# Two tables of tiles in a routed-expert kernel: twelve pairs of tiles placed from the counts of four chunks

## The chip, the cores and the metric

One core of one Trainium2 chip runs the whole program. The metric is the device time of one execution in microseconds (us). The engines are named as in the profile: PE (TensorE matmul), PEld (TensorE weight load), DVE (VectorE), ACT (ScalarE), POOL (GpSimd) and SP (SyncE, which here only starts DMAs). A difference of 0.5% is about what a measurement of this kernel can tell from none.

## The reference

Sixteen sequences of 256 tokens with 128 features pass through an RWKV-like block and then through a layer of eight experts. In short:

```python
xn = _ln(x, ln1_g, ln1_b); xp = _shift(xn)
k, v = mix(xn, xp, mix_k) @ Wk, mix(xn, xp, mix_v) @ Wv
r = sigmoid(mix(xn, xp, mix_r) @ Wr)
x = x + r * _wkv(k, v, time_decay, time_first) @ Wo     # a / b, two scans over the 256 tokens
yn = _ln(x, ln2_g, ln2_b); yp = _shift(yn)
x = x + sigmoid(yn @ Wfr) * (square(relu((0.5 * yn + 0.5 * yp) @ Wfk)) @ Wfv)
# then, on a layer norm of the residual stream
scores = einsum('btd,ed->bte', x, gate_w)
topk_scores, topk_idx = top_k(scores, 2); topk_probs = softmax(topk_scores)
hidden = silu(x @ w12[e, :256].T) * (x @ w12[e, 256:].T)      # for the two chosen experts e
y = sum of topk_probs * (hidden @ w3[e].T)
```

All arithmetic is float32. Each of the 4096 tokens goes to two of eight experts, so there are 8192 rows of expert work.

## The kernel before, in words

The program is written by hand, one block of code per engine, with semaphores between them. It has two parts.

**The token part.** The tokens are cut into eight chunks of 512 (four tiles of 128). Each engine runs a list of steps with lags (`pipeline`, L199): in turn i it executes the steps in the order of its list, each on chunk i minus its lag. DVE's list is `place` (lag 4), `ln3` (3), `last_ln1` (2), `label` (4), `wkv_sums` (0), `ln3_apply` (3), `ln2` (1), `invert` (0), `pick` (3), `gated_ffn` (2), `receptance` (0). Turns 5 to 7 stand in a hardware loop (`Fori`) on each engine, the others are written out. The statistics of the first layer norm (`ln1`) are made in groups of chunks: chunk 0, chunk 1, chunks 2 to 4 in a DVE loop, and, within turn 2 (`last_ln1`), chunks 5 to 7 in another DVE loop. `pick` chooses the two experts of each token, PE's `ranks` counts the tokens before each one with the same expert, and `place` adds them to `seen`, the running count per expert. `dispatch` on POOL writes each token's row (128 features, the number of its result row, its probability) with eight indirect DMAs per chunk into `rows_d`, a DRAM area with one region per expert. SP's `keep` copies each finished chunk of the residual back to `x_all`.

**The table.** When chunk 7 has been counted, PE sums `seen` over the partitions (L778). From these counts DVE computes in a chain of small instructions (L1021 to L1051) how many 128-row tiles each expert has, and for each of 72 slots the first row in `rows_d` (`slot_row`) and the first column of its expert's weights (`slot_w`). The first two slots of each pair come with a flag that tells whether the pair needs rows of the last chunk. SP and ACT each fill the rest of four experts' last tiles (`fill_pads`, L239). PE meanwhile runs four products that nobody reads (`warm_up`), as it does with three others in `turn_m` of the last chunk.

**The expert part.** The 72 slots are handled as 36 pairs (`rounds`, L218), in a loop of six pairs a pass. For pair q: SP loads its rows with two DMAs into `xg` (six buffers; pair q waits for the result of pair q-6, `yo_ready`); PE transposes them (L791), ACT copies the transpose (L611) and ahead of that the weights of the two slots (L620); PE computes the up product into `p_up` (two buffers, L801); ACT takes the tanh (L605); DVE makes `gate_h` and `hid` (L1058, L1062); PE computes the down product (L813); DVE copies the row numbers to `result_row` (L1069) and multiplies with the probability into `yo` (L1073); POOL scatters the pair with two indirect DMAs into `res_d` (L443). PE's order is: transposes of pair q+1, up product of q, down product of q-1. At the end SP waits until the scatters of the lower experts have landed and loads eight chunks of lower results, then eight of higher ones (L310); DVE and POOL add them and ACT stores.

Of the kernel before, what the change touches and what calls it, by code (L numbers as in the profile page):

```python
# [41 lines left out]
EARLY = 3  # L42
# [3 lines left out]
def build(nc, x_in, w_in, v_in, experts_in, out):  # L46
    ctx = ExitStack()
    with ctx:
# [59 lines left out]
        total = sb("total", [P, E]); total_i = sb("total_i", [P, E], I32)  # L108
        ntile_i = sb("ntile_i", [P, E], I32); ntile = sb("ntile", [P, E]); cum = sb("cum", [P, E])
        ones_e = sb("ones_e", [P, E]); slot_no = sb("slot_no", [P, SLOTS])  # L110
        past = sb("past", [P, SLOTS, E]); past_tiles = sb("past_tiles", [P, SLOTS, E])
        slot_e = sb("slot_e", [P, SLOTS]); slot_first = sb("slot_first", [P, SLOTS])
        slot_row = sb("slot_row", [P, SLOTS], I32); slot_w = sb("slot_w", [P, SLOTS], I32)
        pair_slot = sb("pair_slot", [P, BUFS, PAIRS // BUFS]); used = sb("used", [P, TOPK, BUFS, PAIRS // BUFS])
        pair_end = sb("pair_end", [P, EARLY]); is_late = sb("is_late", [P, EARLY])
        late_wait = sb("late_wait", [P, EARLY], I32)
# [9 lines left out]
        result_row = [sb(f"result_row{n}", [P, 2], U32) for n in range(BUFS)]  # L126
        o_all = sb("o_all", [P, TOPK, TILES, D])
# [20 lines left out]
        dispatched idle_filled pad_filled last_dispatched late_rows late_wait_ready  # L148
        total_done total_int table_steps table_w table_row table_used
        z1_wait_taken y1_wait_taken experts_in  # L150
        xg_T xgT_ready up_done tanh_ready gate_h_ready hid_ready down_done
        yo_ready""".split() + [f"o_in{k}_{c}" for k in range(TOPK) for c in range(CHUNKS)]\
            + ["lower_added", "lower_added_pool", "higher_added"]
        names += [f"{n}{b}" for n in ("xg_loaded", "scattered") for b in range(BUFS)]
        S = {n: sem(n) for n in names}
# [11 lines left out]
        def after_dispatched(eng, c):  # L167

            if not is_last(c):
                after(eng, "dispatched", 16 * TPC * TOPK * c)  # L170
# [26 lines left out]
        def pipeline(eng, steps):  # L197

            lags = [lag for _, lag in steps]
            first, last = min(lags), CHUNKS - 1 + max(lags)
            lo, hi = max(lags) + 1, CHUNKS - 1 + min(lags)

            def turn(i):
                for step, lag in steps:
                    if not isinstance(i, int) or 0 <= i - lag < CHUNKS:
# [9 lines left out]
        def rounds(eng, steps, first_round):  # L217

            lags = [lag for _, lag in steps]
            last_round = (PAIRS - 1 + min(lags) - (BUFS - 1)) // BUFS

            def turn(r, u):
                for step, lag in steps:
                    if not isinstance(r, int) or 0 <= r * BUFS + u - lag < PAIRS:
                        off, place = divmod(u - lag, BUFS)
                        step(r * BUFS + (u - lag), r + off, place)

            for i in range(min(lags), first_round * BUFS):  # L230
                turn(i // BUFS, i % BUFS)
            with eng.Fori(first_round, last_round + 1) as r:
                for u in range(BUFS):
                    turn(r, u)
            for i in range((last_round + 1) * BUFS, PAIRS + max(lags)):
                turn(i // BUFS, i % BUFS)
# [18 lines left out]
        def _(sp):  # L255
# [9 lines left out]
            pipeline(sp, [(keep, 0)])  # L265
# [18 lines left out]
            sp.wait_ge(S["table_row"], 1)  # L284

            def load(q, r, u):

                first_row = first_rows(q)
                if isinstance(q, int) and q < EARLY:

# [823 lines left out]
```

## Time and profile before

| what | value |
|---|---|
| three runs | 345.4, 346.33, 346.85 us; median 346.33 us |
| the profiled execution | 345.16 us, of which the span is 343.1 us |
| busy share of the span | PE 77%, DVE 73%, POOL 62%, ACT 58% |
| granted TensorE clock, mean | 0.928 |
| chain that ended last | issue 30%, DVE 26%, POOL 20%, DMA 5%, PE 3% |
| PE, busy tenths in 40 slices | 0588599998969879676839534899999999999600 |
| DVE, the same | 3079998999799997998825448166666666666784 |
| PE clock, the same | 9999899999989999996998955999999999999955 |

A slice is 8.6 us. The last row but two is to be read from the left: the token part runs to about slice 24, the table is the dip behind it, and then PE's digits stand at 9 until the last scatters. In the rows, a number in square brackets is the idle time of the engine just before the instruction and what ended it.

### The profile page before, as it was taken

The numbers are of one execution on the slowest core, as the hardware profiler recorded it, in microseconds if no ns is written. First come the engines' busy times: TensorE is split into PE (matmuls) and PEld (weight loads), VectorE is DVE, ScalarE is ACT, GpSimd is POOL, SyncE is SP. The second block draws the span as 40 slices with busy tenths as digits, with TensorE's granted clock in tenths as the row PEclk, the third lists the DMA queues.
The fourth block names the chain that finished last, engine by engine and source line by source line (L and its number), as shares of the span: only waits on it lengthen the run. The fifth ranks groups of instructions, "written<-read, shape, count | busy, mean of one in ns | idle before, by whom it ended". The sixth has DMA issues, their size and how long they took to land.

```text
span 343.1 us, 6748 instructions
## 1 busy us (share of the span) xinstructions
PE 265.0 (77%) x1697; PEld 206.3 (60%) x1698; DVE 248.9 (73%) x790; ACT 197.3 (58%) x413; POOL 213.8 (62%) x227
## 2 busy tenths in 40 slices
PE   0588599998969879676839534899999999999600
PEld 0234266675737547464636332699999999999600
DVE  3079998999799997998825448166666666666784
ACT  2547478787857668565536213367777776766100
POOL 5224456357858878587687677346666666666690
PEclk9999899999989999996998955999999999999955
DMA  7920000001100111011011214433333333333686
GB/s 262 447 65 2 0 0 2 31 4 46 48 31 31 38 48 39 32 39 54 26 39 54 70 40 118 93 88 91 94 93 90 92 87 88 86 95 107 232 262 228
DMA packets 22405, 29.07 MB, mean 85 GB/s; under 512 B 4317, under 2 KB 15583, under 8 KB 22128
## 3 DMA queue, kind: packets, MB, share of 16 engines
q1 hardware_dynamic: 14832, 13.45, 13.7%
q0 software_dynamic: 4352, 8.47, 7.6%
q10 hardware_dynamic: 3200, 6.90, 5.5%
q8 instruction: 9, 0.15, 0.2%
q14 instruction: 12, 0.10, 0.1%
HBM read 15.09 MB, written 12.14 MB: 79 GB/s over the span
## 4 chain that ended last, share of the span: by engine, by line
issue 30%; DVE 26%; POOL 20%; DMA 5%; PE 3%; SPq 1%; DVEq 1%; POOLq 1%; ACT 1%
POOL res_d L443 11%; POOL rows_d L418 5%; DVE st L827 4%; DVE rden L888 2%; DVE den L878 2%; DVE num L882 2%; DVE xm L932 2%; DVE mv L834 2%; DMA o_all<-res_d 2%; DMA res_d<-yo,result_row 2%; POOL rs L367 2%; POOL gated L382 1%; DMA rows_d<-rows,pos 1%; DVE ekv L877 1%; DVE x L902 1%
## 5 line engine op out<-in xcount | busy, mean ns | idle before, releaser
L443 POOL DMA_INDIRECT res_d<-yo,result_row x72 | 71.2, 988 | 39.1 <-issue 29.6
L418 POOL DMA_INDIRECT rows_d<-rows,pos x64 | 66.3, 1037 | 22.6 <-issue 22.0
L801 PE MATMUL p_up<-xgT,w_up 128*128 128x128 f32 x576 | 70.2, 275 | 0.0
L801 PEld LDWEIGHTS p_up<-xgT,w_up 128*128 128x128 f32 x576 | 67.2, 192 | 0.0
L1058 DVE SCALAR_TENSOR_TENSOR gate_h<-th,p_up 128x512 f32<-128x512 f32 x36 | 24.7, 687 | 38.5 <-ACT th L605 38.5
L620 ACT ACTIVATE w_up<-w_exp 128x512 f32 x72 | 41.3, 622 | 10.7 <-issue 10.2
L716 PE MATMUL p_up<-ysum,w_sb 128*128 128x512 f32 x64 | 34.7, 650 | 4.5 <-POOL ysum L397 4.5
L605 ACT ACTIVATE th<-p_up 128x512 f32<-128x512 f32 x36 | 21.5, 597 | 27.6 <-PE p_up L801 27.6
L728 PEld LDWEIGHTS p_f<-wfv_half,kk 128*128 128x128 f32 x256 | 30.9, 192 | 4.7 <-issue 4.3
L728 PE MATMUL p_f<-wfv_half,kk 128*128 128x128 f32 x256 | 32.0, 277 | 0.0
L888 DVE RECIPROCAL rden<-den 128x512 f32<-128x512 f32 x8 | 26.7, 3343 | 0.0
L1062 DVE TENSOR_TENSOR hid<-gate_h,p_up 128x512 f32<-128x512 f32 x36 | 24.7, 686 | 1.6
L561 ACT ACTIVATE hr<-p_up 128x512 f32<-128x512 f32 x32 | 18.8, 586 | 10.1 <-PE p_up L716 10.1
L350 POOL TENSOR_TENSOR rs<-var,neg_half 128x8 f32<-128x8 f32 (+1 forms) x4 | 11.6, 2912 | 20.4 <-DVE var L849 20.4
L675 PE MATMUL p_up<-xn,w_mix 128*128 128x512 f32 x32 | 19.3, 689 | 3.3 <-ACT xn L489 3.3
L567 ACT ACTIVATE kk<-hr 128x512 f32<-128x512 f32 x32 | 20.2, 630 | 1.0
L813 PE MATMUL p_f<-w_exp,hid 128*128 x144 | 19.1, 276 | 1.3 <-DVE hid L1062 1.3
L716 PEld LDWEIGHTS p_up<-ysum,w_sb 128*128 128x128 f32 x64 | 11.7, 205 | 13.5 <-issue 8.0
L813 PE MATMUL p_r<-w_exp,hid 128*128 x144 | 19.1, 276 | 0.2 <-DVE hid L1062 0.2
L895 DVE TENSOR_TENSOR rw<-gated,rden 128x512 f32<-128x512 f32 x8 | 15.3, 1911 | 4.7 <-POOL gated L382 4.5
L813 PEld LDWEIGHTS p_f<-w_exp,hid 128*128 128x128 f32 x144 | 17.5, 192 | 1.5 <-issue 1.5
L647 PE MATMUL p_f<-w_sb,ident 128*128 128x512 f32 x10 | 7.8, 934 | 13.7 <-DMA w_sb<-weights 9.7
(153 smaller groups left out, 548.2 us busy)
## 6 DMA issues: line engine op xcount, KB each, us to landing
xg<-rows_d SPq DMA_DIRECT2D x72, 65.0 KB, 1.9
o_all<-res_d SPq DMA_DIRECT2D x16, 256.0 KB, 4.7
w_exp<-experts ACTq DMA_DIRECT2D x1, 3072.0 KB, 17.0
x_all<-x SPq DMA_DIRECT2D x10, 256.0 KB, 2.3
out<-x_all ACTq DMA_DIRECT2D x8, 256.0 KB, 2.4
x_all<-x SPq DMA_DIRECT2D x1, 1536.0 KB, 15.7
res_d<-yo,result_row POOLq DMA_INDIRECT x72
rows_d<-rows,pos POOLq DMA_INDIRECT x64, 2.4
```

The costliest lines, as they stand in the source:

```text
L418: pool.indirect_dma_start(out=rows_d[:, :], out_offset=bass.IndirectOffsetOnAxis(ap=row, axis=0), in_=rows_of[is_last(c)][:, t, k, :], in_ ...
L443: pool.indirect_dma_start(out=res_d[:, :], out_offset=bass.IndirectOffsetOnAxis(ap=row, axis=0), in_=yo[u][:, n, :], in_offset=None, bound ...
L567: act.activation(kk[:, f, :], hr[:, f, :], ACT.Square).then_inc(S["kk_ready"], 1)
L605: act.activation(th[:, :, :], p_up[u % 2][:, :, 0:H], ACT.Tanh, scale=0.5).then_inc(S["tanh_ready"], 1)
L620: act.activation(w_up[u % 2][:, n, :], w_exp[:, bass.ds(first_col, 2 * H)], ACT.Copy)
L716: pe.matmul(p_h[f % 2][:, :], W("Wfk")[:, f * P:(f + 1) * P], ysum[:, :, :].rearrange("p b l -> p (b l)"), start=True, stop=True)\
L728: mm = pe.matmul(p_f[:, t * P:(t + 1) * P], kk[:, f, t * P:(t + 1) * P], wfv_half[:, f * P:(f + 1) * P], start=(f == 0 and t == 0), stop=( ...
L801: mm = pe.matmul(p_up[u % 2][:, n, h * P:(h + 1) * P], w_up[u % 2][:, n, h * P:(h + 1) * P], xgT[u % 2][:, n, :], start=True, stop=True)
L813: mm = pe.matmul((p_r, p_f)[u % 2][:, n * D:(n + 1) * D], hid[u % 2][:, n, j, :], w_exp[:, bass.ds(first_col[n] + (2 * H + j * D), D)], st ...
L888: dve.reciprocal(rden[:, :], den[:, :]).then_inc(S["rden_ready"], 1)
L1058: dve.scalar_tensor_tensor(out=gate_h[:, :, :], in0=th[:, :, :], scalar=1.0, in1=p_up[u % 2][:, :, 0:H], op0=ALU.add, op1=ALU.mult).then_i ...
L1062: dve.tensor_tensor(hid[u % 2][:, :, :, :].rearrange("p n j m -> p n (j m)"), gate_h[:, :, :], p_up[u % 2][:, :, H:2 * H], ALU.mult).then_ ...
```

## The change

The rows of the first four chunks make 32 tiles' worth of work before the last four are known. The change builds a first table from the counts of chunks 0 to 3 (`early_table`, in DVE's turn 7, between `gated_ffn` and `receptance`), which holds full tiles only and fills 24 slots, that is, twelve pairs. PE sums the counts for it in its turn 8 (`count_early`) into the bank of `p_k`. The second table (`late_table`, the last step of DVE's list) spreads what is left over 48 slots; what it must know of the first one is computed by `early_shares` in turn 10, behind `label`. The twelve early pairs lead the expert part, which still begins behind the last chunk on PE, ACT, DVE and POOL. Their 24 loads are issued by SP in its turn 5, behind the sixth `keep`, into buffers of their own that lie in the memory of `o_all`; their results lie there too. Besides this:

- no engine's `pipeline` and no part of the expert stage is a hardware loop any more, and both loops in `ln1_group` are written out;
- `result_row` is gone: POOL's scatter reads the row numbers from `xg`, and so the load of pair q (from pair 18 on) waits for the scatter of pair q-6 to land, where it waited for `yo_ready`;
- all `warm_up` products but the first are gone; the down products go to `p_tok` and `p_f` in place of `p_r` and `p_f`;
- the first late pair waits for the last dispatch, the pads and the second table; the early flag chain is gone.

```diff
-EARLY = 3
+EARLY_CHUNKS = 4
+EARLY_PAIRS = 12
+EARLY_SLOTS = 2 * EARLY_PAIRS
+LATE_SLOTS = SLOTS - EARLY_SLOTS
...
-            for i in range(first, lo):
-                turn(i)
-            with eng.Fori(lo, hi + 1) as i:
-                turn(i)
-            for i in range(hi + 1, last + 1):
-                turn(i)
+            for i in range(min(lags), CHUNKS + max(lags)):
+                for n, (step, lag) in enumerate(steps):
+                    if 0 <= i - lag < CHUNKS:
                         step(i - lag)
+                    for pair_step, q in woven.get((i, n), ()):
+                        pair_step(q)
...
+            def load(q):
+
+                sp.load(row_numbers, slot_row[0:1, 2 * q:2 * q + 2])
+                b = buffer_of(q)
+                if q >= EARLY_PAIRS + BUFS:
+                    sp.wait_ge(S[f"scattered{b}"], 32 * ((q - EARLY_PAIRS) // BUFS))
...
+            pipeline(sp, [(keep, 0)], {(5, 0): [(load_early, q) for q in range(EARLY_PAIRS)]})
...
-            pool.wait_ge(S["last_dispatched"], 16 * TPC * TOPK)
-            pool.wait_ge(S["pad_filled"], 16 * E)
-            pool.wait_ge(S["idle_filled"], 16)
-            pool.memset(late_mark[:, :], 0.0).then_inc(S["late_rows"], 1)
...
-                if is_last(c):
-                    after(pe, "trr_ready", CHUNKS)
-                    warm_up(3, p_tok)
                 after(pe, "xm_ready", c + 1)
...
-            pe.wait_ge(S["table_w"], 1)
-            warm_up(4, p_f)
...
-                    with dve.Fori(first, last) as c:
+                    for c in range(first, last):
                         ln1(c)
...
+            def early_table(c):
+
+                if c != EARLY_CHUNKS:
+                    return
+                some = EARLY_SLOTS
+                dve.wait_ge(S["early_counts"], 1)
+                early_link(dve.tensor_scalar(part[:, :], p_k[:, 0:E], 1.0 / P, (1 - P) / (2.0 * P), ALU.mult, ALU.add))
+                early_link(dve.tensor_scalar(full[:, :], part[:, :], WHOLE, -WHOLE, ALU.add, ALU.add))
...
+            def early_shares(_):
+
+                early_link(dve.tensor_scalar(early_cum[:, 1:E + 1], full_cum[:, :], float(EARLY_SLOTS), None, ALU.min))
...
+            pipeline(dve, [(place, 4), (ln3, 3), (last_ln1, 2), (label, 4), (wkv_sums, 0), (ln3_apply, 3), (ln2, 1),
+                           (invert, 0), (pick, 3), (gated_ffn, 2), (early_table, 3), (receptance, 0),
+                           (late_table, 4)],
+                     {(10, 3): [(early_shares, 0)]})
+
+            rest([(gate_hidden, 0), (weigh, 1)], (0, 0))
```

On DVE, the end of turn 7. Before (the row of `rw` is the last of the loop's body):

```order
L964 TENSOR_TENSOR gap<-best 128x4
L176 REGISTER_ALU
L916 SCALAR_TENSOR_TENSOR ffn<-trr,p_f 128x512 [waits x3_ready,trr_ready,fv_done]
L895 TENSOR_TENSOR rw<-gated,rden 128x512 [waits wo_done,rden_ready,gated_ready]
L212 REGISTER_ALU
```

The same place now:

```order
L962 SCALAR_TENSOR_TENSOR ffn<-trr,p_f 128x512 [waits x3_ready,trr_ready,fv_done]
L1076 TENSOR_SCALAR part<-p_up 128x8 [waits early_counts]
L1077 TENSOR_SCALAR full<-part 128x8 [waits early_steps]
L1078 SCALAR_TENSOR_TENSOR full_cum<-ones_e,full 128x8 [waits early_steps]
L1079 TENSOR_SCALAR full_coef<-full 128x8
L1080 TENSOR_TENSOR past<-slot_no,full_cum 128x192 [waits early_steps]
L1082 TENSOR_TENSOR past_rows<-past,full_coef 128x192 [waits early_steps]
L1083 TENSOR_REDUCE slot_e<-past 128x24
L1084 TENSOR_REDUCE slot_first<-past_rows 128x24 [waits early_steps]
L1085 SCALAR_TENSOR_TENSOR slot_row<-slot_no,slot_first 128x24 [waits early_steps]
L1087 TENSOR_SCALAR slot_w<-slot_e 128x24
L941 TENSOR_TENSOR rw<-gated,rden 128x512 [waits wo_done,rden_ready,gated_ready]
```

Ten instructions now stand between `ffn` and `rw`, seven of which wait for another engine or for the one before.

On PE, the passage from the token part to the expert part. Before:

```order
L778 MATMUL p_r<-seen,ones 128x8 [waits spot_ready,seen_ready]
L647 MATMUL p_f<-w_sb,ident 128x512 [waits table_w]
L647 MATMUL p_f<-w_sb,ident 128x512 x3
L791 MATMUL p_tr<-ident,xg 128x128 [waits xg_loaded0,experts_in]
```

Now (`o_raw` is the memory in which the early rows lie):

```order
L853 MATMUL p_r<-seen,ones 128x8 [waits spot_ready,seen_ready]
L801 MATMUL p_tr<-ident,o_raw 128x128 [waits early_loaded0]
L801 MATMUL p_tr<-ident,o_raw 128x128
L801 MATMUL p_tr<-ident,o_raw 128x128 [waits xgT_ready,early_loaded1]
L801 MATMUL p_tr<-ident,o_raw 128x128
L820 MATMUL p_up<-xgT,w_up 128x128 [waits ekv_ready,early_steps,relu_done,weights_copied,xgT_ready]
```

The unread products are gone and the first transposes no longer wait for the table.

On ACT, the same passage, now. Before, the two weight copies of the second pair stood ahead of the first `xgT`, and the load of `slot_w` waited for `table_w`:

```order
L257 DMA rows_d<-pad 128x130
L620 TENSOR_LOAD slot_w [waits experts_in,early_w]
L623 ISA
L624 ACTIVATE w_up<-w_exp 128x512
L623 ISA
L624 ACTIVATE w_up<-w_exp 128x512
L610 ACTIVATE xgT<-p_tr 128x256 [waits xg_T]
L620 TENSOR_LOAD slot_w
```

The four pad DMAs that ACT issues still stand ahead of its first weight copy.

## Rows read from the trace of the kernel before

**Rows 1.** Busy time by stretch: stretch, length, each engine's busy us, clock, DMA.

```profile
24.10:172.70 148.60, 124.16 (x633) 82.14 (x633) 135.47 (x418) 102.27 (x221) 97.71 (x90) 0.95 0.08 28
240.00:300.00 60.00, 60.00 (x541) 60.00 (x540) 40.43 (x102) 42.04 (x84) 39.89 (x42) 1.00 0.34 90
```

**Rows 2.** Timeline of DVE, first-norm statistics: start, length, instruction, idle before it.

```profile
7.14 0.87 DVE L827 BATCH_NORM_STATS2 st<-x_all 128x6 f32<-128x128 f32 x4 [1.27 <-DMA x_all<-x]
...
8.67 0.16 DVE L849 TENSOR_SCALAR var<-mv 128x4 f32<-128x4 f32 x1
17.53 0.87 DVE L827 BATCH_NORM_STATS2 st<-x_all 128x6 f32 x4 [8.70 <-DMA x_all<-x]
...
24.12 0.69 DVE L877 TENSOR_TENSOR ekv<-ek,p_up 128x512 f32<-128x512 f32 x1 [0.20 <-issue]
...
41.09 0.86 DVE L827 BATCH_NORM_STATS2 st<-x_all 128x6 f32 x4
...
48.22 0.69 DVE L877 TENSOR_TENSOR ekv<-ek,p_up 128x512 f32<-128x512 f32 x1
```

**Rows 3.** Timeline of DVE, POOL and SP at the end of turn 7.

```profile
156.94 1.28 POOL L382 TENSOR_TENSOR gated<-tr,num 128x512 f32<-128x512 f32 x1
...
158.25 3.95 DVE L895 TENSOR_TENSOR rw<-gated,rden 128x512 f32<-128x512 f32 x1 [1.38 <-POOL gated L382]
...
159.56 20.17 SPq L263 DMA_DIRECT2D x_all<-x  x2
...
160.39 1.25 POOL L374 TENSOR_TENSOR x_all<-x_all,x 128x512 f32<-128x512 f32 x1
```

**Rows 4.** Timeline from the last normed chunk to the third expert pair.

```profile
197.70 1.11 DVE L932 TENSOR_SCALAR xm<-x,mv,rs 128x128 f32<-128x128 f32 x4 [0.32 <-POOL rs L404]
...
208.32 2.02 ACTq L244 DMA_DIRECT2D rows_d<-pad  x4
...
208.81 0.76 DVE L1034 TENSOR_TENSOR past<-slot_no,cum 128x576 f32<-128x576 f32 x1
...
210.64 5.77 PE L647 MATMUL p_f<-w_sb,ident 128*128 128x512 f32 x8 [4.08 <-DVE slot_w L1036]
...
211.82 2.19 ACT L620 ACTIVATE w_up<-w_exp 128x512 f32 x4 [5.26 <-issue]
...
220.98 0.69 DVE L1058 SCALAR_TENSOR_TENSOR gate_h<-th,p_up 128x512 f32<-128x512 f32 x1 [7.41 <-ACT th L605]
...
226.36 0.69 DVE L1058 SCALAR_TENSOR_TENSOR gate_h<-th,p_up 128x512 f32<-128x512 f32 x1 [1.37 <-ACT th L605]
```

**Rows 5.** PE by stretch: stretch, length, busy us, granted clock, DMA.

```profile
214.00:216.00 2.00, 2.00 (x5) 0.79 0.62 125
```

**Rows 6.** Timeline of one pair in the steady expert part.

```profile
258.31 0.38 PE L791 MATMUL p_tr<-ident,xg 128*128 128x128 f32 x2
...
259.64 0.60 DVE L1073 TENSOR_SCALAR yo<-p_r,xg 128x128 f32<-128x128 f32 x2
...
261.01 0.97 POOL L443 DMA_INDIRECT res_d<-yo,result_row  x1 [0.56 <-issue]
...
262.29 0.97 POOL L443 DMA_INDIRECT res_d<-yo,result_row  x1 [0.30 <-issue]
```

**Rows 7.** The tile xg, 244 to 300 us: its loads, issue to landing.

```profile
DMA to landing us min/median/max: 1.8/1.9/2.0
```

**Rows 8.** The tile xg, 302 to 312 us: its loads, issue to landing.

```profile
DMA to landing us min/median/max: 2.1/2.6/3.2
```

**Rows 9.** DMA queues, 306 to 311 us: packets, MB, share of 16 engines.

```profile
q8 instruction: 1, 0.02, 1.9%
```

**Rows 10.** The page, part 3 and part 6: one queue; one kind of issue, us to landing.

```profile
q8 instruction: 9, 0.15, 0.2%
...
rows_d<-rows,pos POOLq DMA_INDIRECT x64, 2.4
```

**Rows 11.** Timeline of SP behind its last load of rows.

```profile
314.42 15.25 SPq L310 DMA_DIRECT2D o_all<-res_d  x16
```

More of the change, by code:

```diff
@@ L195, in build, with pipeline @@
         block = ctx.enter_context(nc.Block())
-        def pipeline(eng, steps):
+        def pipeline(eng, steps, woven={}):
             lags = [lag for _, lag in steps]
[L202 to L207, printed above, removed]
-                        step(i - lag)
-            for i in range(first, lo):
-                turn(i)
-            with eng.Fori(lo, hi + 1) as i:
-                turn(i)
-            for i in range(hi + 1, last + 1):
-                turn(i)
@@ new lines, in buffer_of, with up_of, down_of, rest @@
+        def buffer_of(q):
+            return BUFS + q if q < EARLY_PAIRS else (q - EARLY_PAIRS) % BUFS
+        def up_of(q):
+            return 1 if q < LAST_SINGLE else (q - LAST_SINGLE) % 2
+        def down_of(q):
+            if q < LAST_SINGLE:
+                return p_r[:, 2 * P:4 * P]
+            return (p_tok, p_f)[(q - LAST_SINGLE) % 2][:, 0:2 * P]
+        def rest(steps, done):
+            lags = [lag for _, lag in steps]
+            for i in range(min(done) + min(lags), PAIRS + max(lags)):
+                for (step, lag), first in zip(steps, done):
+                    if first <= i - lag < PAIRS:
+                        step(i - lag)
@@ new lines, in gate_hidden @@
+            def gate_hidden(q):
+                after(dve, "tanh_ready", q + 1)
+                after(dve, "hid_ready", q)
+                b = up_of(q)
+                dve.scalar_tensor_tensor(out=gate_h[:, :, :], in0=th[:, :, :], scalar=1.0, in1=p_up[b][:, :, 0:H],
+                                         op0=ALU.add, op1=ALU.mult).then_inc(S["gate_h_ready"], 1)
+                after(dve, "gate_h_ready", q + 1)
+                after(dve, "down_done", q - 1)
+                dve.tensor_tensor(hid[q % 2][:, :, :, :].rearrange("p n j m -> p n (j m)"), gate_h[:, :, :],
+                                  p_up[b][:, :, H:2 * H], ALU.mult).then_inc(S["hid_ready"], 1)
@@ new lines, in weigh @@
+            def weigh(q):
+                after(dve, "down_done", q + 1)
+                b = buffer_of(q)
+                if q >= EARLY_PAIRS + BUFS:
+                    dve.wait_ge(S[f"scattered{b}"], 32 * ((q - EARLY_PAIRS) // BUFS))
+                for n in range(2):
+                    last = dve.tensor_scalar(yo[b][:, n, :], down_of(q)[:, n * D:(n + 1) * D],
+                                             xg[b][:, n, D + 1:D + 2], 0.5, ALU.mult, ALU.mult)
+                last.then_inc(S["yo_ready"], 1)
```

364 lines of the change are left out of this document (208 added, 156 removed).

## The prediction

> **What bounds the kernel now.** I read the page first (who is busy and in which slices), then busy times by stretch, then the timeline at the places that the change touches. The page's shares of the span say little, as the parts have different limits. By stretch there are two regimes. From 24.1 to 172.7 us DVE is busy 135.5 of 148.6 us [rows 1]: the token part goes at DVE's pace, and a microsecond of DVE work taken out of it or put into it counts in full. From 240 to 300 us PE is busy 60.00 of 60.00 us with 541 matmuls [rows 1]. A pair takes 26 of them (16 up, 8 down, 2 transposes), so 541 / 26 = 20.8 pairs in 60 us, 2.9 us each: the expert part goes at PE's pace, and 36 pairs take 104 us in whatever order they come. The change does not take one product out of this. It can only begin the stage earlier, make the token part shorter or longer, or break PE's pace.
>
> **Terms of the sum**, against the profiled execution (span 343.1 us, 2.06 us around it, 345.16 in all; the median of the runs is 1.17 us above it, and I add that at the end).
>
> *The two written-out loops of the first norm.* One pass over a chunk in straight code takes 8.67 + 0.16 - 7.14 = 1.69 us to its end, 1.6 to the next instruction; three passes in the loop take 24.12 - 17.53 = 6.6 us [rows 2]. Three at 1.6 are 4.8: 1.8 us less. The second loop runs from 41.09 to 48.22, 7.1 us, of which part is a wait for POOL that may stay [rows 2]; I take 1.5 less (0.8 to 2.3). DVE is the limit behind both. Sum: -3.3. Bounds: -4.1 if all goes, 0 if PE, which is busy 124 of those 148.6 us [rows 1], is then late instead.
>
> *The early table in turn 7.* Ten instructions before `rw`. The nearest rows: the like instruction over 576 elements took 0.76 us [rows 4], these have 192 or 8 elements, so some 0.3 for each of the four larger ones and 0.1 to 0.2 for the small ones, 2.0 us together. But when they come, POOL runs four elementwise instructions without a gap, from `gated` at 156.94 to `x_all`, which ends at 160.39 + 1.25 = 161.64 [rows 3], and DVE's `rw`, issued at 158.25, took 3.95 us, until POOL was through [rows 3]. It ended at 162.20. `full`, the second instruction of the table, is of SBUF operands like `rw`; I take it that it waits until 161.64 too. Then 2.0 us of table and 0.7 us of `rw` end at 164.4: +2.2 us. If the small instructions slip in between POOL's, each waits for one only, and the cost is +1.3; 0 if all of it hides in the time in which `rw` waits anyway.
> The Trainium skill ("SBUF — State Buffer", section "Who interferes with whom") says that DVE and GpSimd share a pair of ports as an exclusive lock, and that whichever instruction issues first holds it for that whole instruction. Taken instruction by instruction this would release DVE after `gated`, and the sum would go by the 1.3; the row of 3.95 us behind three POOL instructions agrees with the lock but not with a release at each end.
>
> *`early_shares` in turn 10.* Five small chained instructions, some 0.2 us each, between `label` and `xm`, which had 0.32 us of idle time ahead of it at 197.70 [rows 4]: +0.6 (0 to 1.0). Everything behind chunk 7 follows from `xm`.
>
> *SP's 24 early loads* stand between the sixth and the seventh `keep`, at 159.56 and some 20 us later, near 179 [rows 3]. They start when the table is done, near 164. Two issues take 0.7 us, and SP now keeps up with a pair every 2.9 us with its register load beside them [rows 1]; between the two I take 1.7 us a pair, 20 us in all, to 184. The seventh `keep` is then 5 us late; POOL wants its copy only a turn later, before it adds the last chunk. Nothing: that turn hides it. At 2.9 us a pair SP would be done at 199 and the last chunk some us late.
>
> *The start of the expert stage.* Before: table, loads, transposes, up product, first `gate_h` at 220.98, third at 226.36, from where the pace is even [rows 4]. Now rows and table are there when PE has counted, but ACT is not: its four pad DMAs run from 208.32 to 210.34 [rows 4] and stand ahead of the first weight copy. So weights from 211.0 to 212.1, `xgT` to 212.5, up product of pair 0 from 213.1. The unread products are gone, so PE comes to it at half clock. Before, the clock came back within 214 to 216 us (mean 0.79, so near 214.8), after PE had been busy since 210.64 [rows 4, 5], 4.2 us. From 212.6 the same gives 216.8: the first up product takes 3.6 us instead of 1.9. Then `gate_h` of pair 0 at 217.4, of pair 1 at 219.6 and of pair 2 near 223.0, against 226.36: -3.3 us. Bounds: -1.5 if the clock comes back 2 us later, -9 if the stage started as soon as the second table is done (212).
>
> *The refill of the six buffers.* This is the wait that the change adds. Queued behind it on SP are all later loads; PE waits for them. The room: pair 12's `yo` ends at 259.64 + 0.60 = 260.24 and pair 15's transposes start at 258.31 [rows 6], so those of pair 18 start three pairs later, at 267.0: 6.8 us. The need now: the first scatter starts 0.77 us behind `yo` [rows 6], the second 1.28 later [rows 6], lands 2.4 later by the dispatches' row [rows 10], SP issues two loads in 0.7 and the last lands 1.9 later [rows 7]: 7.0 us. Before, without scatter and landing, it was some 2.6. So PE's stage loses 0.2 us per round trip, and as `yo` of a pair follows the up products of the two behind it, the round trip closes every four pairs: 18 pairs (18 to 35), 4.5 rounds, 0.8 us. What matters more is that there is no slack left for a late landing. In 302 to 312 us loads took 2.6 at the median and 3.2 at most instead of 1.9 [rows 7, 8], when a packet of the instruction queue moved [rows 9]. Straight code needs more of these: 9 packets served the run [rows 10], most of them the token part's some 200 us, in which PE takes (633 + 633) / 148.6 = 8.5 products and loads a us [rows 1], so about 190 a packet. A pair has 52: one packet per four pairs, four in the 18, while the loop of before fetched nothing in most of its passes. A landing late by 0.7 to 2 us, four times, is up to 7 us more. Range +0.8 to +8; I take +4.
> The Trainium skill ("Runtime: NRT & Kernel Launch", section "Instruction fetch mechanics") says that crossing into the next block of instructions is mostly hidden and that kernels should be unrolled where possible. By it the sum would have 0.8 here; [rows 8, 9] do not contradict it for the engines, but they show it for the landings of other DMAs.
>
> *The end.* The last load of rows now waits for pair 29's scatter, some 4 us later; SP then reads six numbers and issues the loads of lower results, at 318.5 instead of 314.42 [rows 11]. They must be through before the higher ones, which start at 326: +0.4 (0 to 2). The missing `result_row` copies and the turns 5 to 7 without loop: 0 (-1 to +1.5, since a shift of some tenths can let a DVE instruction pass ahead of POOL's three or not).
>
> **Sum.** -3.3 + 2.2 + 0.6 - 3.3 + 4.0 + 0.4 = +0.6 us. 345.16 + 0.6 = 345.8 profiled, 346.9 at the median: no difference that can be told.
>
> **The rivals.**
> *The refill holds* (the skill's rule on fetches, or landings that are late where no buffer is waited for). For it: between 244 and 300 us no landing is over 2.0 us [rows 7]. Against it: [rows 8]. Refill 0.8: the sum is -2.6, median 343.7.
> *The refill pays each packet*, the slower side. One mechanism: late landing of a scatter or a load of pairs 18 to 35, by 1.8 us, four times, with PE idle before the transposes. Refill +8: the sum is +4.6, median 350.9. It decides from about +5.5 on, where the median passes 348.1.
> *The stage starts with the second table.* If ACT's copies ran ahead of its pads, `gate_h` of pair 0 would come at 212.5, 8.5 us earlier: the sum is -4.6, median 341.7. The order of ACT's instructions speaks against it.
> *The early table hides* (0 to 1.3 in place of 2.2, the lock released between POOL's instructions): sum -0.9, median 345.4. The row of 3.95 us speaks against it.
>
> **How the numbers follow.** Forecast 0.40, refill holds 0.27, refill pays 0.18, early start 0.08, hidden table 0.07. Below 344.6 (faster by over 0.5%, about what can be told from no change) lie most of the second and the fourth case and a tail of the first: 0.20 + 0.08 + 0.05 = 0.33. Above 348.1 lie the third and a tail of the first: 0.18 + 0.11 = 0.29. Within: 0.38. The likeliest case by itself spans 344.5 to 349.5; the range reaches from the early start to the paid refill: 341.8 to 351.
>
> **What would show it.** In the profile after: three statistics passes within 4.9 us of DVE at the start; `rw` of turn 7 ending some 5 us behind `gated`'s end or later, with `full` the long one; the first weight copy of the expert part behind ACT's four pad DMAs; half clock for the first up product; PE at 60 of 60 us as long as pairs 0 to 17 run, and small idle times before transposes that name the DMA of `xg` from pair 18 on. I am wrong if PE is busy without a gap to the last pair (then the second case), if the idle times there sum to over 6 us (third), or if the token part ends more than 2 us away from 0.5 us earlier than before.

## The result, and the profile after

The changed kernel takes 350.25 us at the median of six runs (348.38 to 352.92), the kernel before 346.03: a ratio of 1.0123 with a 95% interval of 1.0081 to 1.0166, so 1.2% slower, 4.2 us. That is inside the stated range (341.8 to 351) and outside its likeliest case (344.5 to 349.5), and closest to the number of the rival "the refill pays each packet" (350.9). Most of the difference from the forecast lies in the token part, though, where that rival has nothing. The profiled execution is the slowest of the six (352.92, span 351.1), 2.7 us above the median; against the 343.1 of before it has 8.0 us to explain.

DVE, the first norm. The columns are start, length, instruction, idle time before it:

```profile
18.32 0.87 DVE L873 BATCH_NORM_STATS2 st<-x_all 128x6 f32<-128x128 f32 x4 [9.29 <-DMA x_all<-x]
...
23.03 0.17 DVE L895 TENSOR_SCALAR var<-mv 128x4 f32<-128x4 f32 x1
25.17 0.69 DVE L923 TENSOR_TENSOR ekv<-ek,p_up 128x512 f32<-128x512 f32 x1 [1.98 <-PE p_up L686]
```

The three passes take 4.9 us, as predicted, and then DVE stands idle for 1.98 us, which it did not before [rows 2]: PE's product is late instead. (The input itself landed 0.8 us later in this execution, 18.32 against 17.53.) This wait belongs to this execution and not to the change. In all ten other profiled executions in which these loops are written out, `ekv` starts 4.8 to 5.0 us behind `st`, where it was 6.6 us before. In the second profile of the changed kernel, for one:

```profile
23.76 0.68 DVE L923 TENSOR_TENSOR ekv<-ek,p_up 128x512 f32<-128x512 f32 x1
```

There `st` started at 18.98.

DVE and POOL in turn 5, before, and then after:

```profile
114.39 1.91 DVE L964 TENSOR_TENSOR gap<-best 128x4 f32<-128x4 f32 x1
116.23 0.67 DVE L916 SCALAR_TENSOR_TENSOR ffn<-trr,p_f 128x512 f32<-128x512 f32 x1
116.83 0.68 DVE L895 TENSOR_TENSOR rw<-gated,rden 128x512 f32<-128x512 f32 x1
...
117.25 1.38 POOL L390 TENSOR_TENSOR x<-ffn,x_all 128x512 f32<-128x512 f32 x1 [0.98 <-DVE ffn L916]
```

```profile
115.59 0.15 DVE L1010 TENSOR_TENSOR gap<-best 128x4 f32<-128x4 f32 x1
115.66 0.68 DVE L962 SCALAR_TENSOR_TENSOR ffn<-trr,p_f 128x512 f32<-128x512 f32 x1
118.14 3.95 DVE L941 TENSOR_TENSOR rw<-gated,rden 128x512 f32<-128x512 f32 x1 [1.79 <-POOL gated L394]
...
118.02 1.30 POOL L402 TENSOR_TENSOR x<-ffn,x_all 128x512 f32<-128x512 f32 x1
```

Before, `gap` came late and lasted until the end of POOL's `gated` (114.99 to 116.28); `ffn` ended behind it, so POOL had to wait for `ffn`, and `rw` slipped in. Now `ffn` is done (116.34) before `gated` starts (116.80), POOL has its next three instructions ready, and `rw` is held. An earlier DVE is the slower one in this turn.

DVE and POOL in turn 7, where the early table stands, and SP's early loads:

```profile
159.91 5.08 DVE L1077 TENSOR_SCALAR full<-part 128x8 f32<-128x8 f32 x1
...
163.67 1.28 POOL L386 TENSOR_TENSOR x_all<-x_all,x 128x512 f32<-128x512 f32 x1
...
166.93 0.68 DVE L941 TENSOR_TENSOR rw<-gated,rden 128x512 f32<-128x512 f32 x1
...
167.84 18.49 SPq L289 DMA_DIRECT2D o_raw<-rows_d  x24
```

`full`, eight elements a row, takes 5.08 us: it waits until POOL's last elementwise instruction is through (164.95), then the table follows and then `rw`, now 0.68 us. This answers to the 3.95 us of [rows 3], and is the step as predicted.

The start of the expert part:

```profile
214.53 1.91 ACTq L257 DMA_DIRECT2D rows_d<-pad  x4
...
217.62 1.15 ACT L624 ACTIVATE w_up<-w_exp 128x512 f32 x2 [4.88 <-issue]
...
219.64 3.25 PE L820 MATMUL p_up<-xgT,w_up 128*128 128x128 f32 x16
...
223.56 0.69 DVE L1103 SCALAR_TENSOR_TENSOR gate_h<-th,p_up 128x512 f32<-128x512 f32 x1 [5.89 <-ACT th L604]
```

Pads, weight copies, an up product at half clock (granted clock 0.50 from 219 to 221 us; 3.25 us where a later one takes 1.95), `gate_h`: the predicted sequence.

The chain of waits in the late pairs (start, length, what), here the round trip from pair 27 to pair 33:

```profile
309.46 0.97 POOL res_d L448
310.73 2.28 DMA res_d<-yo,xg
313.70 2.77 DMA xg<-rows_d
```

Before, the chain had no DMA of `xg` there. Now it has four, this one and:

```profile
276.48 2.57 DMA xg<-rows_d
...
288.89 2.81 DMA xg<-rows_d
...
301.55 2.27 DMA xg<-rows_d
```

The instruction queue moved one packet of 16 KB beside each of the four. The queue's row for 276 to 278 us and for 313.3 to 315 us (288.5 to 290 and 300.7 to 302.2 have such a row too):

```profile
q8 instruction: 1, 0.02, 3.1%
...
q8 instruction: 1, 0.02, 3.8%
```

In the tile `xg` at 244 to 300 us, what PE's idle time ended with and how long a load takes, against 1.9 and at most 2.0 in [rows 7]:

```profile
  DMA xg<-rows_d: 2.7, 5
...
DMA to landing us min/median/max: 1.8/2.2/2.6
```

By stretch (length, busy us of PE, PEld, DVE, ACT, POOL, clock, DMA), as in [rows 1]:

```profile
240.00:300.00 60.00, 58.88 (x523) 58.21 (x523) 37.94 (x80) 40.54 (x81) 38.85 (x40) 1.00 0.23 68
```

That is 523 matmuls in 60 us instead of 541. The loss as `gate_h` shows it, pair 16 and pair 35, before and then after:

```profile
266.94 0.69 DVE L1058 SCALAR_TENSOR_TENSOR gate_h<-th,p_up 128x512 f32<-128x512 f32 x1 [0.90 <-ACT th L605]
...
321.79 0.69 DVE L1058 SCALAR_TENSOR_TENSOR gate_h<-th,p_up 128x512 f32<-128x512 f32 x1 [0.68 <-ACT th L605]
```

```profile
269.51 0.69 DVE L1103 SCALAR_TENSOR_TENSOR gate_h<-th,p_up 128x512 f32<-128x512 f32 x1 [0.97 <-ACT th L604]
...
327.88 0.69 DVE L1103 SCALAR_TENSOR_TENSOR gate_h<-th,p_up 128x512 f32<-128x512 f32 x1 [0.75 <-ACT th L604]
```

From 2.57 us late to 6.09 us late: the refill costs 3.5 us in this execution. Of these, 2.95 us come at four pairs, 20, 24, 28 and 32, whose `gate_h` is 0.52, 0.97, 0.53 and 0.93 us further behind the one before it than the usual 2.90; they are the pairs that stand on PE behind the transposes of the four loads above.

### The profile page after: what moved, and what is told of

Same layout as the page of the kernel before. It is cut to its first block, busy times and chain, and to the rows that moved or that the text cites. A ratio compares the mean times of both kernels' runs of the same rounds, so it can differ in the third digit from the quotient of the medians.

```text
span 351.1 us, 6272 instructions
## 1 busy us (share of the span) xinstructions
PE 265.6 (76%) x1684; PEld 209.0 (60%) x1684; DVE 251.2 (72%) x767; ACT 197.3 (56%) x412; POOL 214.6 (61%) x225
## 4 chain that ended last, share of the span: by engine, by line
DVE 33%; POOL 18%; issue 16%; DMA 10%; PE 5%; ACT 1%; SPq 1%; ACTq 1%; POOLq 1%; DVEq 0%
POOL res_d L448 9%; POOL rows_d L430 4%; DMA res_d<-yo,xg 4%; DVE st L873 4%; DVE rw L941 4%; PE p_up L820 3%; DMA xg<-rows_d 3%; DVE rden L934 3%; DVE num L928 2%; DVE den L924 2%; DMA o_raw<-res_d 2%; DVE xm L978 2%; DVE mv L880 2%; POOL rs L379 1%; POOL gated L394 1%
## 5 line engine op out<-in xcount | busy, mean ns | idle before, releaser
L820 PE MATMUL p_up<-xgT,w_up 128*128 128x128 f32 x576 | 71.5, 278 | 0.0
L820 PEld LDWEIGHTS p_up<-xgT,w_up 128*128 128x128 f32 x576 | 68.6, 195 | 0.0
L448 POOL DMA_INDIRECT res_d<-yo,xg x48 | 48.1, 1001 | 25.9 <-issue 17.2
L727 PE MATMUL p_up<-ysum,w_sb 128*128 128x512 f32 x64 | 37.3, 693 | 4.6 <-POOL ysum L409 4.6
L739 PEld LDWEIGHTS p_f<-wfv_half,kk 128*128 128x128 f32 x256 | 31.7, 196 | 4.8 <-issue 4.3
L739 PE MATMUL p_f<-wfv_half,kk 128*128 128x128 f32 x256 | 32.9, 281 | 0.0
L448 POOL DMA_INDIRECT res_d<-o_raw x24 | 23.3, 971 | 14.8 <-issue 10.2
L727 PEld LDWEIGHTS p_up<-ysum,w_sb 128*128 128x128 f32 x64 | 12.6, 220 | 15.0 <-issue 9.8
L841 PE MATMUL p_tok<-w_exp,hid 128*128 x144 | 19.1, 276 | 0.2 <-DVE hid L1107 0.2
L416 POOL TENSOR_TENSOR rs<-var,neg_half 128x4 f32<-128x4 f32 x8 | 8.3, 1035 | 17.1 <-DVE var L970 16.9
```

The source lines that it names most:

```text
L448: pool.indirect_dma_start(out=res_d[:, :], out_offset=bass.IndirectOffsetOnAxis(ap=row, axis=0), in_=yo[b][:, n, :], in_offset=None, bound ...
L727: pe.matmul(p_h[f % 2][:, :], W("Wfk")[:, f * P:(f + 1) * P], ysum[:, :, :].rearrange("p b l -> p (b l)"), start=True, stop=True)\
L739: mm = pe.matmul(p_f[:, t * P:(t + 1) * P], kk[:, f, t * P:(t + 1) * P], wfv_half[:, f * P:(f + 1) * P], start=(f == 0 and t == 0), stop=( ...
L820: mm = pe.matmul(p_up[b][:, n, h * P:(h + 1) * P], w_up[q % 2][:, n, h * P:(h + 1) * P], xgT[q % 2][:, n, :], start=True, stop=True)
L841: mm = pe.matmul(down_of(q)[:, n * D:(n + 1) * D], hid[q % 2][:, n, j, :], w_exp[:, bass.ds(first_col[n] + (2 * H + j * D), D)], start=(j ...
```

## The experiments

Times are medians; the kernel before ran beside each and stood at 346.0 to 346.4. The changed kernel, run once more:

> The changed kernel once more, unaltered, as the yardstick for the other three. In its first profiled execution (352.92 us, 2.7 us over its median of 350.25) DVE's rw was held for 3.95 us behind POOL's elementwise instructions in turns 4, 5 and 6 and the table's second instruction for 5.08 us in turn 7. If where these holds fall is a matter of chance per execution, another profile shows another pattern and the spread of about 4.5 us comes from it; if they follow from the program's order alone, the pattern is the same and the spread has another source. Median expected 349.5 to 351.

350.77 us (349.95 to 353.01), ratio 1.0138 (1.0097 to 1.018). Its profiled execution (350.30) is 2.6 us faster than the first, and `rw` is again held 3.95 us in the turns 4, 5 and 6, as in every other profile of the changed kernel without the wait that is added further down: those holds follow from the order. In the looped token part of before they are less firm: the kernel before with the refill's wait, further down, has it unchanged, and its profile holds `rw` for 3.95 us in turn 7 alone. By the end of `rw` of turn 7 this execution had lost 3.33 us against before instead of 5.41, so 2.1 of the 2.6 us between the executions lie in the token part: the late product of turn 0 is missing here, which makes 2.1 us at `ekv` of turn 3, counted from the landing of the input; the later input (0.7 us) and less loss in turns 3 to 6 (0.6 us) about cancel. What sets the rest of the spread stays open.

**The refill.**

```diff
                 if q >= EARLY_PAIRS + BUFS:
-                    sp.wait_ge(S[f"scattered{b}"], 32 * ((q - EARLY_PAIRS) // BUFS))
+                    sp.wait_ge(S["yo_ready"], q - BUFS + 1)
...
-                    row = xg[b][:, n, D:D + 1].bitcast(U32)
+                    row = result_row[b][:, n:n + 1]     # DVE copies it in weigh again
```

> The changed kernel, but the row numbers are again copied to result_row and the load of pair q (from pair 18 on) waits for yo of pair q-6, not for its scatter to land. Theory of the prediction (the refill wait is the largest cost): PE has no idle time before the transposes of pairs 18 to 35, the last gate_h comes 3.5 us earlier (the delay that gate_h shows between pair 16 and pair 35 in the first profile: 6.10 - 2.58), time about 346.7. Rival (the idle time there comes from the instruction queue's 16 KB packets, whatever the buffers wait for): most of the 3.5 us stays, time 349.5 or more.

346.57 us (1.0006, 0.9978 to 1.0033), 3.7 to 4.2 less than the changed kernel in its two measurements (350.25 and 350.77). PE by stretch:

```profile
240.00:300.00 60.00, 60.00 (x540) 60.00 (x540) 40.44 (x104) 41.62 (x84) 40.26 (x42) 1.00 0.27 75
```

The idle time is gone, while as many instruction packets moved as in the changed kernel (15 of the 16 KB ones). So the wait is necessary for the loss, and the packets alone cost nothing here. Whether the wait suffices, the kernel before tells, in its loop and with only this changed:

```diff
-                after(sp, "yo_ready", q - BUFS + 1)
+                after(sp, f"scattered{u}", r * 32)
```

> The kernel before, with one wait changed: the load of pair q waits for the scatter of pair q-6 to land instead of for its yo, for the 30 pairs from 6 on, in the loop, where the instruction queue moves few packets. A round trip closes every four pairs, 7 times. Theory of the prediction (0.2 us per round trip, the rest are landings made late by the instruction packets of straight code): 1.5 to 2.5 us slower than before, 347.8 to 348.7. Rival (the round trip itself is longer than predicted, 7.6 us against the 6.8 us of room, as the pairs 21, 25, 29 and 33 of the changed kernel read; packets matter little): 0.8 us each, 5 to 6 us slower, 351.5 to 352.5.

352.15 us, ratio 1.0182 (1.0147 to 1.0217): the rival's time. Its `xg` loads at 244 to 300 us, and its instruction queue at 240 to 326 us:

```profile
DMA to landing us min/median/max: 1.7/1.9/2.1
```

```profile
q8 instruction: 3, 0.05, 0.3%
```

From 244 to 300 us no 16 KB packet moves and the loads are as fast as before. Still the wait costs there: from pair 9 to pair 28 (`gate_h` at 248.36 and 305.32, before at 246.65 and 301.72) 1.89 us are lost, 0.10 us a pair. The two loads of this kernel that do have a packet beside them lie outside that stretch:

```profile
242.19 3.16 DMA xg<-rows_d
...
309.48 2.95 DMA xg<-rows_d
```

The `gate_h` behind them come 1.10 and 0.71 us more than the usual 2.90 behind the one before. Over all 30 pairs the profile loses 4.8 us (0.16 after pair 5, 4.95 at pair 35); it is the fastest of the six executions, and the median lost 5.8. So both halves of the theory are there, in other sizes. The round trip itself exceeds the room even where every load is quick, by about twice what I had said (the trips that start with pairs 8 to 23 take 6.9 to 7.3 us from the end of `yo` to the transposes, 7.1 on average), and a load beside a packet adds 0.5 to 1.1 us. For the 18 pairs of the changed kernel 0.10 us a pair would be 1.8 of its 3.5 us; this split is an estimate, as no run has the changed kernel's order without its packets.

**The start of the stage.**

```diff
-                           ... (first_norm, 2), (late_pads, 5)], {})
-            rest([(turned_rows, -1), (tanh, 0), (expert_weights, -2)], (0, 0, 0))
+                           ... (first_norm, 2)], {(11, 0): [(expert_weights, 0), (expert_weights, 1)]})
+            turned_rows(0)
+            turned_rows(1)
+            late_pads(CHUNKS - 1)
```

> The changed kernel with ACT's first four weight copies issued in its turn 11, before the last chunk is counted, and its four pad DMAs behind the first two copies of the transposes. Theory of the prediction (ACT's order holds the start of the expert stage): the first gate_h, which came 11.2 us after the last update of seen, comes at about 5 us after it: w_up and the rows are there, two transposes, xgT and an up product at half clock remain. The third pair is 4 to 6 us earlier against the token part, time about 345.5. Rival (the half clock eats it, since PE starts the stage earlier and stays at 1.2 GHz for longer, or the first late pairs wait for pads and loads): gain under 2 us, 348.5 or more.

344.89 us (0.9945, 0.992 to 0.9969), 5.4 to 5.9 less than the changed kernel. ACT's pads now run beside PE's product:

```profile
211.56 3.62 PE L825 MATMUL p_up<-xgT,w_up 128*128 128x128 f32 x16
...
212.31 1.92 ACTq L257 DMA_DIRECT2D rows_d<-pad  x4
...
215.85 0.69 DVE L1108 SCALAR_TENSOR_TENSOR gate_h<-th,p_up 128x512 f32<-128x512 f32 x1 [0.90 <-ACT th L604]
```

The first `gate_h` is 6.2 us behind the last update of `seen` (209.62) instead of 11.2 (212.33 to 223.56). The half clock costs 3.62 instead of 1.95 us and takes back no more than that. What the change had made possible stood behind ACT's own list: in the changed kernel ACT was done with the last `rows` at 212.75, with its four pad DMAs at 216.44 and with reading `slot_w` at 217.62, when the first weight copy began. The edit moves the pads and the copies, so it doesn't say how the 5.0 us divide between them.

**The early table, moved.** Twice: into turn 8, and, as that missed the idle time by a turn, into turn 9, the early loads behind the seventh `keep` both times.

```diff
-                     ... (gated_ffn, 2), (early_table, 3), (receptance, 0), ...  {(10, 3): [(early_shares, 0)]}
+                     ... (gated_ffn, 2), (receptance, 0), ...                    {(10, 5): [(early_shares, 0)]}
     # in place(c), behind the update of seen: early_table(c), then early_table(c - 1)
-            pipeline(sp, [(keep, 0)], {(5, 0): [...load_early...]})
+            pipeline(sp, [(keep, 0)], {(6, 0): [...load_early...]})
```

> The changed kernel with the ten instructions of the early table moved from turn 7 to turn 8, behind the count of the fifth chunk, where DVE was idle for 4.12 us before pos; early_shares stand behind xm of turn 10, ahead of an idle time of 4.4 us; SP's 24 early loads are issued behind the seventh keep instead of the sixth. Theory of the prediction (the table cost 2.2 and the shares 0.6 because nothing covered them there): 2.5 to 3.0 us faster than the changed kernel, about 347.5. Rival (the held rw of turn 7 costs its 3.3 us without the table too, and only the table's own 2 us are saved; or SP's later loads delay the expert stage): 349 to 350.5.

350.45 us (1.0112, 1.0074 to 1.0149): no gain, the rival's time, but not for its reason. I had read the idle time of the next chunk as that of this one, so nothing covers the table here either: DVE works on it from 162.90 to 165.29 us, right behind the update of `seen`.

> As the kernel with the table in turn 8, but the table stands one chunk later, behind the count of the sixth chunk: there lies the idle time of 4.0 us before pos (in turn 9), which the earlier edit missed by a turn, so that its 2.3 us were again added to DVE's path. Theory (the table costs only where nothing covers it): against the changed kernel 2 to 3 us are saved up to the last update of seen, about 347.5 to 348.5. Rival (other waits, on PE's p_f and the dispatches, set the pace of turns 8 to 11 and take the gain back): 349.5 or more.

350.19 us (1.0118, 1.0079 to 1.0156): the rival again. `rw` of turn 7 ended 2.1 us earlier than in the second profile of the changed kernel, but the last update of `seen` came only 0.5 us earlier. In between, on DVE and POOL:

```profile
179.08 3.80 DVE L1086 SCALAR_TENSOR_TENSOR slot_row<-slot_no,slot_first 128x24 int32<-128x24 f32 x1
...
179.34 1.28 POOL L402 TENSOR_TENSOR x<-ffn,x_all 128x512 f32<-128x512 f32 x1
180.56 1.05 POOL L409 TENSOR_TENSOR ysum<-yn 128x512 f32<-128x512 f32 x1
181.55 1.28 POOL L386 TENSOR_TENSOR x_all<-x_all,x 128x512 f32<-128x512 f32 x1
```

The idle time in DVE's row is in part the time in which POOL works on elements, so the table's ninth instruction, put there, is held. Whether POOL's dispatches of the last two chunks, which run without a gap, take back the rest was only argued.

**POOL lets `rw` go first.**

```diff
                 after(pool, "xm_ready", c)
+                after(pool, "rw_ready", min(c + 3, CHUNKS))
                 pool.tensor_tensor(x3[:, :, :], ...
```

> The changed kernel with one more wait: POOL adds ffn into x3 only when DVE's rw of the turn is done, so that rw meets an idle POOL. Theory (rw is slow only because POOL's four elementwise instructions follow each other without a gap): rw takes 0.7 instead of 3.95 us in turns 4 to 6, and a held rw costs 1.3 us per turn more than the other pattern: 3 to 4 us faster than the changed kernel, 347. Rival (DVE needs the results of the same POOL instructions right behind rw, spots and seen are held instead, and POOL itself starts 0.7 us later): within 1 us of the changed kernel, 350 to 351.5.

344.83 us (0.9959, 0.9937 to 0.9981), 5.4 to 5.9 less than the changed kernel, more than the theory said. Turn 5, DVE and POOL:

```profile
112.96 0.69 DVE L942 TENSOR_TENSOR rw<-gated,rden 128x512 f32<-128x512 f32 x1
...
113.82 1.27 POOL L403 TENSOR_TENSOR x<-ffn,x_all 128x512 f32<-128x512 f32 x1 [0.90 <-DVE rw L942]
```

POOL gives 0.90 us, `rw` takes 0.69 us, and a turn (from the end of one `rw` to the end of the next) takes 20.4 us in turns 4 to 6. In the two profiles of the changed kernel it is 21.7 us in turns 5 and 6 and 23.4 or 24.6 in turn 4. The same line in the kernel before:

> The kernel before with only the one wait added that lets DVE's rw run ahead of POOL's x3. Theory (the held rw costs the kernel before as much as the changed one, 1.3 us or more in each of turns 4, 6 and 7): 341 to 342.5. Rival (it pays only where rw is held in every turn, as in the written-out code; in the loop of before turn 5 is free of it and POOL's 0.7 us later start takes the rest): 345 or more. Against the three mended versions this tells what the two tables are worth by themselves: if those stand at 333 to 335 and this one at 341, about 7 us.

341.01 us (0.9841, 0.9805 to 0.9876), 5.1 less than before: the theory. The hold was a cost of both kernels: the wait changes no work and no operand, only who goes first, and `rw` takes 0.7 us in every turn.

**The token part written out, alone** (the kernel before without the `Fori` in `pipeline` and in `ln1_group`):

```diff
-                    with dve.Fori(first, last) as c:
+                    for c in range(first, last):
...
-            with eng.Fori(lo, hi + 1) as i:
-                turn(i)
```

> The kernel before, with its token part and both loops of the first norm written out as in the changed one; the table, the unread products and the expert part (with its loop) stay as they were. Theory of the prediction (loops of the first norm cost 3.3 us, the other turns nothing): 343. Rival, from the profiles of the changed kernel (in turn 0 DVE waits for PE instead and gains 0.4, the second loop gains 0.6, and then the order in which DVE and POOL reach each other changes: rw is held 3.95 us in turn 5 too, worth +1.3 to +1.9): 346 to 347.5, and the last gate_h within 1 us of that before. The end of the program: POOL's last drain took 6.6 us before and 8.56 us in every profile of the changed kernel; if that comes from the written-out token part, it is 8.56 here and 2 us are added; if it comes from the expert part, it stays 6.6.

344.98 us (0.9957, 0.9932 to 0.9982): 1.4 us less (0.6 to 2.4), between the two. Its profile has the gain that the theory wants at `ekv` of turn 3 (2.1 us earlier than before, though the input landed 0.8 us later), then holds `rw` for 3.95 us in all four of the turns 4 to 7, and `rw` of turn 7 ends where it did before (162.28 against 162.20). Its last `gate_h` is 0.2 us earlier than before; 1.2 us of the 1.4 between the two profiled spans (341.7 and 343.1) lie behind it, in the end of the program. POOL's last drain, the DRAIN with which each engine's program closes, is 6.6 us.

**Together.** The three edits on the changed kernel; then POOL's late scatters in a loop; then the table moved as well:

> The changed kernel with three of the earlier edits together: loads wait for yo (and result_row is back), ACT's first weight copies ahead of its pads, POOL's x3 behind rw. If the three causes are independent (each alone gave 4.2, 5.9 and 5.9 us against 350.77 and 350.25), the sum is 16 us: 334.5. If they overlap (the earlier start of the stage meets loads, pads or POOL's dispatches that are not ready, so that only the later one counts): 338 or more.

335.65 us (0.9698, 0.9663 to 0.9733): the causes add up to within about 1 us, and this is 3.0% faster than the kernel before and 4.2% faster than the changed one. The kernel before can have the line for `rw` too (341.01 us, run beside this one). Against that, the mended change is worth 5.4 us, or 1.6%, where I had expected about 7.

```diff
+            with pool.Fori(0, LATE_ROUNDS) as r:
+                for u in range(BUFS):
+                    q = r * BUFS + (EARLY_PAIRS + u)
...
```

> The same, with POOL's 48 scatters of the 24 late pairs in a loop of six pairs a pass, as before. POOL's last drain took 8.56 us in all seven kernels whose scatters are written out and 6.6 us in the three in which they are a loop. Theory (the drain is longer by 1.96 us because of the written-out scatters): 6.6 us again and 2 us less than the kernel beside it. Rival (another part of the straight expert stage, or the early pairs' own semaphores, sets it): 8.56 stays, same time.

335.40 us (0.9691, 0.9659 to 0.9724): the same time, and POOL's last drain is 8.57 us. The written-out late scatters are not its cause.

> The same with the scatter loop, and the early table in the idle time of turn 9 with SP's early loads behind the seventh keep. Theory (DVE's 2 us of table in turn 7 count in full once rw is no longer held behind POOL): 1.5 to 2 us less than the kernel beside it. Rival, from the last call (from rw of turn 7 to the last update of seen it was 44.7 us with the table in turn 7, and 46.4 to 46.9 us with the table behind it: POOL's dispatches pace turns 9 to 11): less than 0.5 us.

337.05 us (0.9726, 0.9679 to 0.9773): no gain; the intervals overlap, so a loss is not shown either. In its profile `past_rows` of the moved table is held for 4.06 us.

## Why the prediction came out as it did

The number lies in the range, and part of that is luck: a term that was put at nothing cost 2 to 2.7 us, more than its upper bound, the end cost 0.8 to 1.5 us more than its term, and only the width of the range took that in. By its own steps, in the two profiled executions of the changed kernel, whose 8.0 and 5.4 us divide as follows (each the change in lateness of a row against before):

| step | predicted | first profile | second profile | read from |
|---|---|---|---|---|
| input lands later | none | +0.8 | +1.45 | `st` 17.53 to 18.32 and 18.98 |
| loops of the first norm | -3.3 (-4.1 to 0) | -0.3 | -2.4 | `ekv` of turn 3 |
| turns 3 to 6, who passes whom | 0 (-1 to +1.5) | +2.65 | +2.05 | `ekv` of turn 3, `rw` of turn 6 |
| early table | +2.2 | +2.25 | +2.25 | `rw` of turns 6 and 7 |
| shares, and turns 8 to 11 | +0.6 | +0.75 | +0.65 | last `seen` |
| start of the stage | -3.3 | -3.6 | -3.7 | `seen` to `gate_h` |
| refill | +4.0 | +3.5 | +4.0 | `gate_h` 16 and 35 |
| the end | +0.4 (0 to 2) | +1.9 | +1.2 | last `gate_h` to the end |

**The step that failed is that the token part keeps what DVE saves.** The last `seen` came 6.2 and 4.0 us later than before, where the prediction had 0.5 us earlier and called itself wrong from 2 us away from that; so by its own sign it was wrong here. The loops themselves are worth about what it said: counted from the landing of the input, `ekv` of turn 3 is 2.3 to 3.5 us earlier than before in ten of the eleven profiles with the loops written out, and 0.3 in the first profile of the changed kernel, where PE was late in turn 0. What took the gain back is the term for DVE and POOL passing each other, put at 0 (-1 to +1.5): from `ekv` of turn 3 to `rw` of turn 6 it cost 2.0 to 2.7 us in all seven profiles that have the written-out turns and not the added wait, as DVE is held by POOL in turn 5 too. With `rw` let go first, and all else as in the changed kernel, the same stretch is 4.1 us shorter than before. The sentence "a microsecond of DVE work taken out of it or put into it counts in full" is what the runs refute: with both loops and all turns written out the kernel before gained 1.4 us, not 3.3, and by `rw` of turn 7 at most 0.7 us was left (counted from the landing of the input). The share of busy time was high in part because held instructions count as busy: `rw` is booked with 3.95 us of which 0.7 is work.

**The table and the stage** were right in mechanism and size (the first up product took 3.25 us, where I had 3.6). The row of 3.95 us behind several POOL instructions predicted the 5.08 us of `full` to its end: held until POOL's chain is over. The Trainium skill's sentence on the lock ("SBUF — State Buffer", section "Who interferes with whom": the first to issue holds it for that whole instruction) agrees that DVE waits, but in every hold of 3.8 us or more DVE was not let in where one POOL instruction ended and the next began. In turn 3 it was (last section).

**The refill was right in sum and in mechanism, with the two parts mis-sized.** I put 0.8 us on the round trip (7.0 us against 6.8 of room) and 3.2 us on landings delayed by four instruction packets. Four packets came, each beside the load on which PE then waited, and these loads took 2.57, 2.81, 2.27 and 2.77 us where I had 1.9. That the packets would be four is partly luck: the working gave all nine of the run before to the token part, and only five moved there before 210 us. The round trip costs more than I said: a trip of 7.1 us where no packet moves, in the kernel before with that wait, is a loss of 0.4 us every four pairs instead of 0.2. Over 18 pairs that would be 1.8 us, which leaves about 1.7 us for the packets (an estimate, as said). For the trip from pair 27 to pair 33, `yo` ends at 308.68 and the transposes start at 316.52, 7.8 us: all its parts are as summed (0.8, 1.3, 2.3, 0.7) but the load. (The rival's bound is a little off too: by its own sum the median passes 348.1 from a refill of +5.2 us on, not +5.5.)
The Trainium skill's rule that fetching the next block of instructions is mostly hidden ("Runtime: NRT & Kernel Launch", section "Instruction fetch mechanics") agrees with the changed kernel whose loads wait for `yo`: five packets moved from 244 to 300 us and PE was busy without a gap. Where the loads are waited for, the traces show the packets in their landings.

**The end** was near its upper bound. The trace records POOL's last drain with 6.6 us in the kernel before and its three variants, and 8.56 us in the changed kernel and its eight variants; in the first profile everything else had ended at 347.7 of 351.1 us. It is not the written-out token part (6.6 there), nor the late scatters (8.57 in their loop). What sets it is open.

## What to carry to other kernels

Where two engines hold each other up, take "busy" apart before calling an engine the limit: compare each instruction with the shortest of its kind, and first give the held one its turn (one wait on the other engine was worth 5 us in both kernels). A buffer may be freed by the landing of a DMA only if the whole round trip, with the load at its slow end, is shorter than the time that the six buffers give: here that was 6.8 us, trips with quick loads took about 7.1 us and trips with a load beside an instruction packet 7.3 to 8.3 us, and PE paid for each. When work is moved ahead so that a stage can start early, look at what the other engines' lists still do first: four pad DMAs and the weight copies behind them hid 5 us.

## What the hardware showed beyond that

Behind a chain of POOL's elementwise instructions a DVE instruction took the rest of the chain, whatever its own size: 512 elements a row (3.95 us), 24 (3.80) and 8 (5.08). The last two had even started 0.26 and 0.32 us ahead of the chain, while POOL issued an indirect DMA (178.35 to 179.32 us and 159.25 to 160.22 us). It was not always so. Turn 3 of the kernel before, DVE and POOL:

```profile
75.39 1.15 DVE L976 TENSOR_TENSOR spots<-hot,spot 128x32 f32<-128x32 f32 x2
76.46 1.00 DVE L979 TENSOR_TENSOR seen<-seen,chunk_seen 128x8 bf16<-128x8 bf16 x1
...
74.74 1.65 POOL L390 TENSOR_TENSOR x<-ffn,x_all 128x512 f32<-128x512 f32 x1 [3.91 <-DVE ffn L916]
76.35 1.09 POOL L397 TENSOR_TENSOR ysum<-yn 128x512 f32<-128x512 f32 x1
```

`spots` ends with POOL's first instruction and `seen` with its second, though POOL has no gap between them. What decides whether DVE is let in at such an end was not tried.
